# Waits for store landings moved from the end of a stage to their first reader in the next stage

### What does this kernel compute?

```python
xn = _layernorm(x, axis=-1)
x = x + attn(xn, w_qkv, w_o) + ffn(xn, gate_w, gate_up_proj, down_proj)
# attn
scores = einsum('...hqd,...hkd->...hqk', q, k) / sqrt(d_model)
attn = softmax(where(causal, scores, -1e30), axis=-1)
out = einsum('...hqk,...hkd->...qhd', attn, v) @ w_o
# ffn
routing_weights = softmax(hidden @ gate_w.T)
topk_weights, topk_indices = top_k(routing_weights, 2)   # normalised, spread into routed
gate, up = split(einsum('th,ehq->teq', hidden, gate_up_proj), 2)
expert_outputs = einsum('teq,eqh->teh', silu(gate) * up, down_proj)
out = sum(expert_outputs * routed[:, :, None], axis=1)
```

### What does the change do?

The waits for landed stores that closed a block are taken out of it and put into the next block, in the programs of those engines that read what was stored or write memory that the stores read; the semaphores move into objects that outlive a block. At the first seam SyncE, GpSimd, VectorE and ScalarE of attention wait for the spills: VectorE after its first unit of work, the others later in their programs. At the second, SyncE and ScalarE of `experts` wait for the last attention stores, SyncE ahead of loading the sums, ScalarE after its first copy. At the third, ScalarE waits for the experts' stores before its first exponential, and SyncE after the loads of the next group's q and k, which now go ahead of the first `load_join(0)`. Apart from that, the loads of the experts' first four tiles of rows go from the end of the first attention block to step 36 (of 40) of its last group.

```diff
+class Landings:
+    def __init__(self, nc, ctx):
+        def sem(name):
+            return ctx.enter_context(nc.semaphore(name))
+        self.spilled = [sem(f"spilled{u}") for u in range(2)]
+        self.xn_spilled = [sem(f"xn_spilled{u}") for u in range(2)]
+        self.scattered = [sem(f"scattered{r}") for r in range(Y_RING)]
+        self.part_stored = [sem(f"part_stored{b}") for b in range(4)]
+    def wait_spills(self, eng):
+        for u in range(2):
+            eng.wait_ge(self.xn_spilled[u], 16 * NBLK // 2)
+            eng.wait_ge(self.spilled[u], 16 * 4 * NBLK // 2)
+    def wait_experts(self, eng):
+        for q in range(4):
+            eng.wait_ge(self.part_stored[q], 16 * HELD_BLOCKS // 4)
+        for r in range(Y_RING):
+            eng.wait_ge(self.scattered[r], 16 * HALVES * len(range(r, USED_TILES, Y_RING)))
...
 # layernorm_qkv, sync
             every_block(sp, step)
-            for u in range(2):
-
-                sp.wait_ge(xn_spilled[u], 16 * NBLK // 2)
-                sp.wait_ge(spilled[u], SPILLS * NBLK // 2)
...
 # attention, sync
-            else:
-                load_join(0)
 
             def period(g, u, k, where):
                 for s in range(NSTEP):
                     if s == 0 and where != "last":
+                        if where == "first":
+                            landings.wait_spills(sp)
                         load_qk(g + 1, 1 - u, None if where == "first" else SCORES * g)
+                    if s == 0 and where == "resumed":
+                        landings.wait_experts(sp)
+                        load_join(0)
...
+                    if opening and g == final and s == FIRST_SLOTS_STEP:
+                        for q in range(rows.COUNT):
+                            sp.wait_ge(rows_sent[q], 16 * HALVES * TOK // P // rows.COUNT)
+                        for q in range(rows.COUNT):
+                            sp.dma_start(rows.of[q][:, :, :], slot_tile(slot_d, q)).then_inc(rows.loaded[q], 16)
...
                     if kind == "evac":
                         store(final, n)
-                for q in range(rows.COUNT):
-                    sp.wait_ge(rows_sent[q], 16 * HALVES * TOK // P // rows.COUNT)
-                for q in range(rows.COUNT):
-                    sp.dma_start(rows.of[q][:, :, :], slot_tile(slot_d, q)).then_inc(rows.loaded[q], 16)
                 sp.wait_ge(w_o_loaded, 16)
...
-            for u in range(2):
-                sp.wait_ge(o_stored[u], STORES * (groups.stop * NCH // 2 - (closing and u == 1)))
+                for u in range(2):
+                    sp.wait_ge(o_stored[u], STORES * (GROUPS * NCH // 2 - (u == 1)))
...
 # attention, gpsimd, after the first values and shifts
             if opening:
+                landings.wait_spills(pool)
                 nc.gpsimd.iota(j_int[:, :, :], [[1, SLOT_TILES], [0, EXPERTS]], base=0, channel_multiplier=0).then_inc(j_made, 1)
...
 # attention, vector: taken up after the first unit
             def scale_weights():
 
+                landings.wait_spills(dve)
                 V.tensor_reduce(largest[:, :], w_largest[:, :, :], AX.X, ALU.max).then_inc(w_step, 1)
...
 # attention, scalar
+            if opening:
+                landings.wait_spills(act)
+            else:
+                landings.wait_experts(act)
             every_period(period)
...
 # experts
+        def wait_last_stores(eng):
+
+            for u in range(2):
+                eng.wait_ge(state.o_stored[u], STORES * HELD * NCH // 2)
...
             for r in range(rows.COUNT, XG):
                 load_rows(r, r)
+            wait_last_stores(sp)
             sp.dma_start(sums[:, :], sums_d[0].rearrange("h (a t) -> (h a) t", a=P // HEADS)).then_inc(sums_loaded, 16)
...
             every_tile(sp, step)
-            for q in range(4):
-                sp.wait_ge(part_stored[q], 16 * HELD_BLOCKS // 4)
...
             for n in range(USED_TILES):
                 scatter(n)
-            for r in range(YR):
-                pool.wait_ge(scattered[r], 16 * HALVES * len(range(r, USED_TILES, YR)))
...
             x_copy(0, 0)
+            wait_last_stores(act)
             every_tile(act, step)
```

More of the change, by code:

```diff
@@ L45 @@
 HALVES = TS // P
+Y_RING = 4
 ROW = D + 2
@@ L199 @@
 ROWS_STEPS = [1, 1, 1, 1, 12, 16, 20, 24]
+FIRST_SLOTS_STEP = 36
 assert max(len(of) for of in ROW_TILES) <= len(SEND_STEPS)
@@ L329, in load_chunk, with layernorm_qkv @@
     eng.dma_start(stage[:, 2 * FF:2 * FF + D], down[bass.ds(e, 1), rows, :].squeeze(0)).then_inc(loaded, 16)
-def layernorm_qkv(nc, x, w_qkv, gate_w, gate_up, down, xn_d, split_d, v_all, space, tokens, clear, ident, ident_h, ops, stage, w_largest):
+def layernorm_qkv(nc, x, w_qkv, gate_w, gate_up, down, xn_d, split_d, v_all, space, tokens, clear, ident, ident_h, ops, stage, w_largest, landings):
     x_t = x.rearrange("b (n j p) d -> (b n) p j d", j=JT, p=P)
@@ L414, in layernorm_qkv @@
         v_copied = sem("v_copied")
-        spilled = [sem(f"spilled{u}") for u in range(2)]
-        xn_spilled = [sem(f"xn_spilled{u}") for u in range(2)]
+        spilled = landings.spilled
+        xn_spilled = landings.xn_spilled
         SPILLS = 16 * 4
@@ L877, in base, with attention @@
         return self.last[:, (m - HELD_BLOCKS) * JT:(m - HELD_BLOCKS + 1) * JT, :]
-def attention(nc, groups, state, join, ops, split_d, v_all, o_d, sums_d, slots, tokens, slot_d, clear, rows, xn_d, ends, tile_expert, space, weights, ident, w_largest, w_o, w_o_sb, gate_up, down, stage, ffn):
+def attention(nc, groups, state, join, ops, split_d, v_all, o_d, sums_d, slots, tokens, slot_d, clear, rows, xn_d, ends, tile_expert, space, weights, ident, w_largest, w_o, w_o_sb, gate_up, down, stage, ffn, landings):
     with ExitStack() as ctx:
@@ L1787, in _, with experts @@
                     project(NCH - 1, half, slice(1, KC), NCH + 1)
-def experts(nc, rows, slot_d, tile_expert, ffn, y_d, ident_h, x, o_d, sums_d, inv_d, w_o_sb, part_d, clear, space):
+def experts(nc, rows, slot_d, tile_expert, ffn, y_d, ident_h, x, o_d, sums_d, inv_d, w_o_sb, part_d, clear, space, state, landings):
     x_t = x.rearrange("b (n j p) d -> (b n) p j d", j=JT, p=P)
@@ L1801, in experts @@
     GI = 8
-    XG, YR = GI, 4
+    XG, YR = GI, Y_RING
+    STORES = 16 * (GH + 1)
     TERM = [(0, 0), (0, 1), (1, 0)]
@@ L1829, in experts @@
         EARLIER = [16 * GROUPS] * rows.COUNT + [0] * (XG - rows.COUNT)
-        scattered = [sem(f"scattered{r}") for r in range(YR)]
+        scattered = landings.scattered
         xT_done = sem("xgT_done")
@@ L1843, in experts @@
         inv_stored = sem("inv_stored")
-        part_stored = [sem(f"part_stored{b}") for b in range(4)]
+        part_stored = landings.part_stored
         x_back = [sem(f"x_back{b}") for b in range(4)]
@@ L2110, in program @@
         ffn = FfnWeights(nc, ctx, low)
+        landings = Landings(nc, ctx)
         with ExitStack() as throughout:
@@ L2123, in program @@
             space = RouteSpace(nc, throughout)
-            layernorm_qkv(nc, x, w_qkv, gate_w, gate_up, down, xn_d, split_d, v_all, space, tokens, clear, ident, ident_h, ops, stage, w_largest)
+            layernorm_qkv(nc, x, w_qkv, gate_w, gate_up, down, xn_d, split_d, v_all, space, tokens, clear, ident, ident_h, ops, stage, w_largest, landings)
             state = AttentionState(nc, throughout)
@@ L2128, in attend @@
                 attention(nc, groups, state, join, ops, split_d, v_all, o_d, sums_d, slots, tokens, slot_d, clear, rows, xn_d, ends, tile_expert,
-                          space, weights, ident, w_largest, w_o, w_o_sb, gate_up, down, stage, ffn)
+                          space, weights, ident, w_largest, w_o, w_o_sb, gate_up, down, stage, ffn, landings)
             attend(range(0, HELD), None)
-            experts(nc, rows, slot_d, tile_expert, ffn, y_d, ident_h, x, o_d, sums_d, inv_d, w_o_sb, part_d, clear, space)
+            experts(nc, rows, slot_d, tile_expert, ffn, y_d, ident_h, x, o_d, sums_d, inv_d, w_o_sb, part_d, clear, space, state, landings)
             join = Join(nc, throughout, low, v_all.high, part_d, y_d, x, out)
```

### Where does the old version spend its time?

The page is one execution under the profiler, slowest core; times in us unless marked ns, Lnnn a source line. Parts: engine busy times, 40 slices in busy tenths (PEclk is TensorE's granted clock), DMA queues, the critical chain, the costliest instruction groups (busy, mean ns, idle before and its releaser), DMA issues. The chain is left out here.

```text
span 1986.5 us, 54989 instructions
## 1 busy us (share of the span) xinstructions
PE 1881.1 (95%) x20992; PEld 935.0 (47%) x20992; DVE 1587.8 (80%) x1890; ACT 1540.1 (78%) x3280; POOL 779.4 (39%) x1138
## 2 busy tenths in 40 slices
PE   5997799999999999999999999799999979999997
PEld 3554233334334333333433333688888853333333
DVE  7775899999999999999999999444444339999984
ACT  4664288899899989999999899555555659999984
POOL 4443122131635445254362745233333444335340
PEclk9998599999999999999999999999999979999998
DMA  5886335220441404314143241656665434636242
GB/s 179 253 256 170 67 131 169 108 42 16 117 91 58 106 32 112 83 63 98 35 116 77 82 100 48 195 159 199 195 191 163 121 89 144 156 97 165 79 129 85
DMA packets 166297, 237.08 MB, mean 119 GB/s; under 512 B 22361, under 2 KB 120934, under 8 KB 166052
## 3 DMA queue, kind: packets, MB, share of 16 engines
q1 hardware_dynamic: 147508, 180.56, 35.1%
q0 software_dynamic: 12960, 33.71, 4.7%
q10 hardware_dynamic: 5584, 19.42, 2.5%
HBM read 131.09 MB, written 103.56 MB: 118 GB/s over the span
## 5 line engine op out<-in xcount | busy, mean ns | idle before, releaser
L1631 ACT ACTIVATE prob<-pS 128x512 f32<-128x512 f32 (+3 forms) x2560 | 1175.9, 537 | 133.5 <-PE pS L1700 111.8
L1430 DVE TENSOR_REDUCE part_max<-pM 128x2 f32<-128x1024 f32 (+1 forms) x1024 | 1151.0, 1186 | 74.0 <-PE pM L1672 52.0
L1717 PE MATMUL pO<-prob,v_op 128*32 128x128 f32 (+3 forms) x9344 | 678.0, 377 | 8.4 <-POOL prob L1374 6.7
L1700 PE MATMUL pS<-q_op,k_op 50*128 50x512 f16 (+3 forms) x2560 | 646.1, 354 | 3.1 <-ACT prob L1631 1.6
L1672 PE MATMUL pM<-k_op,q_op 48*128 48x512 f16 (+3 forms) x2560 | 555.5, 359 | 33.6 <-DVE part_max L1430 14.9
L1700 PEld LDWEIGHTS pS<-q_op,k_op 50*128 50x128 f16 x2560 | 185.0, 93 | 443.1 <-ACT prob L1631 376.2
L1374 POOL TENSOR_SCALAR_AFFINE_SELECT prob<-prob 128x512 f32<-128x512 f32 x256 | 162.6, 637 | 443.3 <-ACT prob L1631 442.2
L1717 PEld LDWEIGHTS pO<-prob,v_op 128*32 128x32 f32 x9344 | 197.9, 108 | 283.8 <-issue 202.1
L2041 PE MATMUL pGU<-xgT,v_low 128*128 128x256 f16 x1704 | 199.4, 274 | 2.4 <-ACT xgT L1947 2.4
L1672 PEld LDWEIGHTS pM<-k_op,q_op 48*128 48x128 f16 x2560 | 137.5, 94 | 109.9 <-DVE part_max L1430 56.5
L2041 PEld LDWEIGHTS pGU<-xgT,v_low 128*128 x1704 | 165.3, 98 | 32.1 <-issue 6.1
(11 more groups left out here) (178 smaller groups left out, 1435.6 us busy)
## 6 DMA issues: line engine op xcount, KB each, us to landing
slot_d<-clear ACTq DMA_DIRECT2D x36, 516.0 KB, 2.7
split_d<-parts SPq DMA_DIRECT2D x64, 256.0 KB, 2.6
rows<-xn_d SPq DMA_DIRECT2D x64, 256.0 KB
v_low<-y_d SPq DMA_DIRECT2D x32, 512.0 KB, 6.7
q_op<-split_d SPq DMA_DIRECT2D x96, 128.0 KB, 4.6
k_op<-split_d SPq DMA_DIRECT2D x96, 128.0 KB, 7.5
rows<-slot_d SPq DMA_DIRECT2D x36, 258.0 KB
xg<-slot_d SPq DMA_DIRECT2D x35, 258.0 KB, 2.9
```

Source lines behind the costliest of these rows:

```text
L1430: nc.vector.tensor_reduce(part_max[c % 2][:, :, pairs[0], qt % QT, slot], pM[bank][:, :, 0:w], AX.X, ALU.max).then_inc(bank_read[bank], 1)
L1631: nc.scalar.activation(prob[s % RING][:, h, w0:CH], pS[score_bank(GH * s + h)][:, w0:CH], ACT.Exp, scale=kappa).then_inc(exp_done, 1)
L1700: nc.tensor.matmul(pS[score_bank(GH * s + h)][:, w0:CH], k_op[u][rows, i, kt * P:(kt + 1) * P], q_op[u][rows, i, c * CH + w0:(c + 1) * CH] ...
L1717: last = nc.tensor.matmul(pO[h * VW:(h + 1) * VW, w0:w1], v_op[u][:, kt, h, :], prob[s % RING][:, h, w0:w1], start=kt == 0 and w0 == 0, st ...
```

### How long did it take before?

| what | value |
|---|---|
| time, median of 3 runs | 1988.03 us (1987.31 to 1989.78) |
| the profiled execution's own time | 1988.26 us |
| its span in the trace | 1986.5 us |
| TensorE matmul busy | 1881.1 us (95%) |
| VectorE busy | 1587.8 us (80%) |
| ScalarE busy | 1540.1 us (78%) |
| GpSimd busy | 779.4 us (39%) |
| mean granted TensorE clock | 0.974 |

### What happened to the run time?

New time over old: 0.9982, so close to no change.

| what | before | after |
|---|---|---|
| time, median of 22 runs each | 1988.45 us (1987.02 to 1992.66) | 1985.02 us (1981.55 to 1990.09) |
| span of the profiled execution | 1986.5 us | 1980.6 us |
| TensorE matmul busy in it | 1881.1 us | 1877.4 us |
| mean granted clock in it | 0.974 | 0.978 |

The ratio after to before is 0.9982 with a 95% interval of 0.9976 to 0.9988: 3.4 us, between 2.4 and 4.8 us. It lies inside the forecast range (1977.5 to 1985.5), 0.5 us from its slow end, and within 0.2% of before: the forecast gave that outcome 0.24, and 0.72 to a larger gain. The two profiled executions are 5.9 us apart, more than the medians; why is part of what follows.

The account below looks back on a forecast made before the run. Inside the stages TensorE, VectorE and ScalarE were taken as each near full and unchanged, so only the three seams gain: 1.5 + 3 + 1.5 = 6 us, from 1988 to 1982 us, range 1977.5 to 1985.5.

Parts of the forecast that it names:

- first seam: Layer norm to attention: VectorE still waits for the landings, only the barrier and first unit move under the wait; 1.5 us.
- second seam: Attention to experts: early row loads leave the queue ahead of the load of the sums, so the reciprocal starts earlier; 3 us.
- third seam: Experts to attention: TensorE and VectorE may start about 4 us earlier, ScalarE still waits for landings; about 1.5 us gained.
- the queue: Attention to experts: early row loads take 4 x 258 KB out ahead of the sums, 4 us at 257 GB/s.
- the late join: Experts to attention: join's first load behind 12 operand loads holds GpSimd and TensorE's masks; about 1991 us; slower given 0.04.

### Why was the prediction right in time, and where its steps missed?

The change took the time from 1988.45 to 1985.02 us. The main cause is that work which held three seams went out of the path: part of the wait for the stores at the first, the issue of four row loads ahead of the load of the sums at the second, and the wait for the scatters' landing at the third. Over the traces of the kernel before, the changed kernel and six variants of them, the second seam shrinks by 2.2 us and the third by 1.4 us, each with one length in the old order and another in the new, to within 0.4 us; the first gives 0.9 us in the mean, with a spread of 1.2 us. Together that is 4.5 us. About 1.2 us of it is lost again in short pauses of ScalarE, which leaves 3.3 us (4.0 us with another count of the first seam, below), against 3.4 us measured (interval 2.4 to 4.8). The forecast sum was 6 us: its terms were too large, the second above all, and that the time still lies inside the range, by 0.5 us, owes something to luck.

| step of the sum | forecast | old order, in traces | new order, in traces | gain |
|---|---|---|---|---|
| first seam: VectorE's second operation, from the span's start | 1.5 us | 188.8 to 190.0 us, mean 189.3 | 188.2 to 188.6 us, mean 188.4 | 0.9 us |
| second seam: end of the last attention copy to the experts' first hidden rows | 3 us | 16.6 to 17.0 us | 14.5 to 14.7 us | 2.2 us |
| third seam: start of ScalarE's last copy in the experts to the next stage's first exponential (all scatters kept) | 1.5 us | 10.4 us | 9.0 us | 1.4 us |

**First seam: the wait was foreseen, its end wasn't.** The forecast took it that the landings would come when they came before, and that only the barrier and the first unit would move under the wait. VectorE did get its first unit 3.5 us earlier and then waited 2.84 us for the stores. But the landings came later themselves: in the profiled executions the DMA engines were 96% busy until 188.1 us, and before, SyncE's waits for the same stores ended at about 186.8 us. The load of `w_o` (256 KB) now joins the backlog, since the stage starts before that backlog has drained; at the 336 GB/s of that stretch it is worth 0.8 of the 1.3 us. That `w_o` is the reason is read from the order of the issues; a kernel with `w_o` loaded later wasn't tried. The 0.9 us is the least certain of the three gains: counted from ScalarE's last copy of the layer norm and not from the span's start, VectorE's second operation comes 7.3 to 8.5 us later in the old order and 6.1 to 6.6 us in the new, 1.6 us less in the mean.

**Second seam: the right loads, but mostly for another reason.** The forecast counted that the early row loads take 4 us of transfers out of the queue ahead of the sums, and estimated 3 us of gain. The reciprocal came 2.1 us earlier after the last attention copy: 1.6 us because the load of the sums is issued sooner after that copy (1242.67 to 1247.62 instead of 1246.38 to 1252.97), and only 0.5 us because it lands faster after its issue (4.8 instead of 5.3 us). Four other loads of 258 KB ahead of it were still in the queue. So the term that failed is the queue: it was priced at 4 us of transfer time and gave 0.5 us, and most of the gain is SyncE's time to issue the four row loads (1.76 us from the first to the last). The moved wait itself gave nothing here, as the row loads had covered it: before, SyncE's wait for the last attention stores, behind them, took 0.03 us.

```profile
L1214 SPq EVENT_SEMAPHORE  x3: 28/28/28, 1250.7 to 1986.1; - x3
```

How much of the gain would be left with the row loads early and the wait in its old place wasn't tried. With the row loads early and the wait moved at this seam alone, and the rest as before, the seam shortened by the same amount (17.3 to 15.1 us from the copy's start), and the kernel took 1985.8 us (ratio 0.9992, 0.9983 to 1.0001).

**Third seam: right size by luck, wrong reason.** The forecast read the gap behind the last scatter, 4.6 us to the next stage's first matmul, as a landing wait, so that TensorE and VectorE would start some 4 us earlier and ScalarE would wait for the landing alone. All three start only 1.4 us earlier, with no landing wait left on ScalarE. Before, the last scatter's landing came at 1621.06, 1.1 us after its issue had ended, and GpSimd left its waits at 1621.27: so only 1.3 us of the 4.6 went on the landing. The rest, 3.1 us in the changed kernel, is mostly the DRAIN, the instruction with which GpSimd leaves its stage: 2.83 us before, where it starts after the landing, and in the changed kernel it ends 2.84 us after the last scatter's issue (the scatter landed at 1616.53, the next stage begins at 1618.5). With the last two scatters left out, so that GpSimd's last one ended 3.7 us before ScalarE's last copy, the next stage began 0.3 us behind that copy, and the kernel took 1980.2 us (ratio to before 0.9962, 0.9947 to 0.9977).

**Not foreseen: ScalarE's pauses.** In every trace of the kernels with all three seams changed, ScalarE loses 0.3 us at one and the same place in each of groups 3, 4, 7 and 13, 1.2 us in all. (Shifts of 0.3 us in groups 9 and 10 cancel.) In group 4 the exponential falls back while the score matmul that it reads keeps its lead; here are the lines of before and of the changed kernel, of which only the second has ScalarE idle ahead of the exponentials of 128 columns:

```profile
583.18 0.76 ACT L1631 ACTIVATE prob<-pS 128x256 f32<-128x256 f32 x3 [0.17 <-PE pS L1700]
```

```profile
580.07 0.87 ACT L1660 ACTIVATE prob<-pS 128x128 f32<-128x128 f32 x4 [0.21 <-issue]
```

"Issue" means that ScalarE waited for nothing that the profile shows. ScalarE's program got some waits more ahead of the groups; with the second seam alone changed, whose added waits stand behind group 11, the pauses in groups 3, 4 and 7 aren't there. What makes the pauses isn't shown.

**The rival that was named, the late join, came about in part.** The forecast's way to end slower, at about 1991 us, was that the first load of the join (the parts of the output that the last attention stage adds) holds GpSimd, and with it the masks that TensorE needs. That load now stands behind twelve loads of q and k. GpSimd waits 7.4 us for it, and in the changed kernel's trace TensorE 1.3 us for the mask behind it. The twelve loads are slow: 132 GB/s, against 347 GB/s for the join's data that follow:

```profile
1621.00:1630.00 9.00, 8.48 (x65) 2.94 (x63) 6.76 (x8) 6.71 (x18) 3.19 (x7) 0.55 1.05 132
1632.00:1640.00 8.00, 7.98 (x96) 2.48 (x92) 7.68 (x7) 7.70 (x15) 2.78 (x3) 1.00 1.10 347
```

(windows of the changed kernel; the last number is GB/s). Each of the twelve writes 16 partitions. The Trainium skill (SBUF — State Buffer, "Door 1: The DMA port swizzle") states that partitions 0 to 15 reach only 4 of the 16 ports, with 104 GB/s measured there; the trace agrees in kind, with 132 GB/s in a stretch with several such loads behind one another, to different partitions. What the late join costs in the mean isn't settled. With its first load put back ahead of those of q and k the changed kernel took 1985.03 us (ratio 0.9981, 0.9972 to 0.9989), no different from the change; with the join late in the kernel before it took 1990.75 us (1.0007, 0.9999 to 1.0016). TensorE waited 1.3 to 2.3 us for the mask in the three traces where its full clock was back within 8.1 us of the stage's first exponential, and not at all where the half clock lasted 13.7 us. In two of those three a second half-clock stretch of 6.8 us followed, and the group took 88.0 and 88.7 us, against 83.5 us with the early load and the clock back as soon.

**The clock makes the profiled pair look better than the change is.** The profiled executions differ by 5.9 us, the medians by 3.4. After the first seam TensorE runs at half clock, and the full clock comes back at a time that varies; the group's length follows it, whichever kernel it is (join late and early: its first load behind or ahead of those of q and k; added matmuls: three more for TensorE after each unit of work ahead of the first group):

| kernel | half clock lasts beyond the first exponential | group 0: first exponential to the next group's |
|---|---|---|
| changed | 8.7 us | 87.00 us |
| before, second seam changed | 8.8 us | 87.25 us |
| before, join late | 8.8 us | 87.27 us |
| changed, two scatters less | 12.9 us | 88.45 us |
| before, added matmuls | 14.1 us | 88.75 us |
| changed, join early | 15.9 us | 89.55 us |
| changed, added matmuls | 17.7 us | 90.23 us |
| before | 18.5 us | 90.78 us |

Each us of half clock there costs 0.4 us, and neither order has the short stretches to itself. So 3.8 us of the lead in the profiled pair comes from the clock here and can't be put down to the change. The seams of that pair give 4.1 us; the pauses take 1.2 us back, and a slower pace of the experts in that trace another 1.3 us (354.6 against 353.4 us), a length that varies as much between traces of either order. The Trainium skill (TensorE: Matmul & The Clock Gate, "What's actually happening") says that the monitor behind the clock runs freely and doesn't start anew with the kernel. The table fits with that, since the same code gets its clock back at different times; that this is what makes a spread of 10 us, no run here shows. Over the 22 runs of the changed kernel the time goes with the mean granted clock: 1982.3 us in the mean of the five runs at 0.978, 1986.3 us in the eight at 0.974, 1990.1 us in the one at 0.971. That the change gains mostly by bringing the clock back sooner isn't borne out: it is faster at the same mean granted clock too. In one session, the runs at 0.974, 0.975 and 0.976 took 1989.0, 1987.9 and 1987.0 us in the mean in the kernel before (6, 7 and 5 runs), and 1985.4, 1984.2 and 1984.7 us in the changed kernel with the join's first load put back ahead (3, 3 and 4 runs): 2.3 to 3.7 us less. The changed kernel itself, in another session, took 1986.3 and 1984.4 us at 0.974 and 0.975 (8 and 4 runs). A small part may still be the clock's: 6 of the 22 runs of the changed kernel reached 0.977 or 0.978, and none of the 41 runs of the kernel before whose clocks are known.

### What carries over to other kernels?

A wait for a landing that is moved to its first reader saves only the time until the next thing in line stops the reader. Here that was the stage's own first load, which joins the same DMA queue; at the second seam the issue of other loads, which covered the wait already; and the 2.8 us that GpSimd needs to leave a stage after a scatter. So look, for each seam, at which instruction ends last after the move, and keep loads that nobody needs yet out of the backlog that the moved wait still stands on. Where the clock's return varies from run to run by more than the change is worth, don't take the gain from a pair of traces: lay them over each other instruction by instruction, take the steps at the places changed, and compare those over several traces.

### What did the runs show of the hardware that was not expected?

- With three matmuls added after each unit of work ahead of the first group, TensorE, busy for 68.6 us on end at half clock (matmuls of 48 rows by 512 columns beside the units' own), stayed at a granted clock of 0.50 all the while; the full clock came back 14.1 us after the first exponential of the attention groups. Why it did not come back earlier wasn't tried.
- GpSimd's DRAIN at the end of the experts took 2.83 us in the kernel before, where it started after the scatters had landed, and ended 2.84 us after the last scatter's issue in the changed kernel. Where ScalarE's last copy ended later than that DRAIN, the next stage's first matmul came 0.3 us behind the copy.
- In a stretch of the changed kernel with loads that write 16 partitions each, the DMA engines moved 132 GB/s; in one with loads over 128 partitions, 347 GB/s.
